# Final node phases of a four-layer graph kernel: one chunk per turn in place of lockstep groups of four

### Which function is being tuned?

```python
# layer 2 (batch norm folded to a scale s3 and a shift t3, statistics known by then)
x = _layernorm(x + relu(s3 * (x @ L2_gnn_W) + t3))            # the third norm
# layer 3 without incoming edges: degree 1, the self loop alone
h = relu(x @ L3_gnn_W1.T + L3_gnn_b1)
x = _layernorm(x + sigmoid(h @ L3_gnn_W2.T + L3_gnn_b2))      # the fourth norm, the output
```

### Which lines change?

`node2` uses the helper `in_turn` on PE, ACT and DVE, which other phases use already. In turn k an engine does each of its steps once, each for the chunk that lies as many turns back as the number beside the step says. The four chunks in flight thus stand at different steps. `h` waits for `relu0` of the chunk that had the slot before, and `relu` on ACT for `y` of it in place of `vec`. The transfers are issued by `run` in place of `run_groups`: the store of chunk k-2, then the load of chunk k+3, then the store of k-1 and so on, one by one in place of four by four. Every instruction on data stays as it was, and so do the buffers and the sizes.

The diff:

```diff
--- before.py
+++ after.py
@@ -116,19 +116,6 @@
             body(i, range(P.slots))
     if P.chunks % P.slots:
         body(P.chunks // P.slots, range(P.chunks % P.slots))
-
-
-def in_groups_ahead(eng, P, first, body):
-
-
-    groups = P.chunks // P.slots
-    assert P.chunks % P.slots == 0
-    for u in range(P.slots):
-        first(0, u)
-    body(0, range(P.slots), True)
-    for i in range(1, groups - 1):
-        body(i, range(P.slots), True)
-    body(groups - 1, range(P.slots), False)
 
 
 def in_turn(eng, P, stages):
@@ -716,7 +703,7 @@
                 def store(i, u):
                     P.wait(sp, "out2", P.at(i, u))
                     yield out.rearrange("(k p t) f -> k p (t f)", p=TILE, t=TILES)[P.at(i, u) + first, :, :], flat(u)
-                run_groups(P, load, store)
+                run(P, load, store)
                 P.all_done(sp)
             node2(P_node2, 0)
 
@@ -1156,31 +1143,31 @@
 
             def node2(P):
                 def h(i, u):
-
                     P.landed(pe, "ld", i, u)
+                    P.free(pe, "relu0", i, u)
                     one(at_bank(P, u, 0), M["wl2"], P.B["in0"][:, u, :]).then_inc(P.s("h"), 1)
 
-                def body(i, us, more):
-                    for u in us:
-
-                        P.free(pe, "out2", i, u)
-                        P.wait(pe, "vec", P.at(i, u))
-                        one(at_bank(P, u, 1), C[:, :], P.B["b"][:, u, :]).then_inc(P.s("y"), 1)
-                    for u in us:
-                        variance(P, i, u, 0, buf="d")
-                    for u in us:
-                        P.wait(pe, "out", P.at(i, u))
-                        one(at_bank(P, u, 0), M["w31"], P.B["o0"][:, u, :]).then_inc(P.s("hid"), 1)
-                    for u in us:
-                        P.wait(pe, "relu0", P.at(i, u))
-                        one(at_bank(P, u, 1), M["w32"], P.B["a"][:, u, :]).then_inc(P.s("g"), 1)
-                    if more:
-                        for u in us:
-                            h(i + 1, u)
-                    for u in us:
-                        P.wait(pe, "add", P.at(i, u))
-                        centred_rows(P, u, 1, "o0").then_inc(P.s("row"), 1)
-                in_groups_ahead(pe, P, h, body)
+                def var(i, u):
+                    variance(P, i, u, 0, buf="d")
+
+                def g(i, u):
+                    P.wait(pe, "relu0", P.at(i, u))
+                    one(at_bank(P, u, 1), M["w32"], P.B["a"][:, u, :]).then_inc(P.s("g"), 1)
+
+                def rows(i, u):
+                    P.wait(pe, "add", P.at(i, u))
+                    centred_rows(P, u, 1, "o0").then_inc(P.s("row"), 1)
+
+                def y(i, u):
+                    P.free(pe, "out2", i, u)
+                    P.wait(pe, "vec", P.at(i, u))
+                    one(at_bank(P, u, 1), C[:, :], P.B["b"][:, u, :]).then_inc(P.s("y"), 1)
+
+                def hid(i, u):
+                    P.wait(pe, "out", P.at(i, u))
+                    one(at_bank(P, u, 0), M["w31"], P.B["o0"][:, u, :]).then_inc(P.s("hid"), 1)
+
+                in_turn(pe, P, [(0, h), (1, var), (2, g), (3, rows), (0, y), (1, hid)])
                 P.all_done(pe)
             node2(P_node2)
 
@@ -1432,25 +1419,26 @@
             def node2(P):
                 def relu(i, u):
                     P.wait(ac, "h", P.at(i, u))
-                    P.free(ac, "vec", i, u)
+                    P.free(ac, "y", i, u)
                     act(P.B["b"][:, u, :], at_bank(P, u, 0), ACT.Relu, scale=K["s3"], bias=K["t3"]).then_inc(P.s("act"), 1)
 
-                def body(i, us, more):
-                    for u in us:
-                        square(P, i, u, 1, 0.0, "d")
-                    for u in us:
-                        rstd(P, i, u, 0, "h")
-                    for u in us:
-                        P.wait(ac, "z", P.at(i, u))
-                        sigmoid(P, i, u, "e")
-                    if more:
-                        for u in us:
-                            relu(i + 1, u)
-                    for u in us:
-                        row_square(P, i, u, 1)
-                    for u in us:
-                        row_root(P, i, u)
-                in_groups_ahead(ac, P, relu, body)
+                def root(i, u):
+                    rstd(P, i, u, 0, "h")
+
+                def sig(i, u):
+                    P.wait(ac, "z", P.at(i, u))
+                    sigmoid(P, i, u, "e")
+
+                def sq2(i, u):
+                    row_square(P, i, u, 1)
+
+                def root2(i, u):
+                    row_root(P, i, u)
+
+                def sq(i, u):
+                    square(P, i, u, 1, 0.0, "d")
+
+                in_turn(ac, P, [(0, relu), (1, root), (3, sq2), (2, sig), (0, sq), (3, root2)])
                 P.all_done(ac)
             node2(P_node2)
 
@@ -2021,31 +2009,33 @@
                     P.wait(dv, "act", P.at(i, u))
                     tt(P.B["b"][:, u, :], P.B["b"][:, u, :], P.B["in0"][:, u, :], ALU.add).then_inc(P.s("vec"), 1)
 
-                def body(i, us, more):
-                    for u in us:
-                        P.wait(dv, "rstd", P.at(i, u))
-                        P.free(dv, "row", i, u)
-                        tt(P.B["o0"][:, u, :], at_bank(P, u, 1), P.B["h"][:, u, :], ALU.mult).then_inc(P.s("out"), 1)
-                    for u in us:
-                        P.wait(dv, "hid", P.at(i, u))
-                        P.free(dv, "g", i, u)
-                        v.tensor_scalar(P.B["a"][:, u, :], at_bank(P, u, 0), K["b31"], 0.0, ALU.add, ALU.max).then_inc(P.s("relu0"), 1)
-                    for u in us:
-                        P.wait(dv, "g", P.at(i, u))
-                        v.tensor_scalar(P.B["e"][:, u, :], at_bank(P, u, 1), K["b32"], -LIMIT, ALU.add, ALU.max)\
-                         .then_inc(P.s("z"), 1)
-                    for u in us:
-                        P.wait(dv, "sig", P.at(i, u))
-                        tt(P.B["o0"][:, u, :], P.B["e"][:, u, :], P.B["o0"][:, u, :], ALU.add).then_inc(P.s("add"), 1)
-                    if more:
-                        for u in us:
-                            vec(i + 1, u)
-                    for u in us:
-                        row_sums(P, i, u)
-                    for u in us:
-                        P.stored(dv, "st", i, u)
-                        row_normal(P, i, u, 1)
-                in_groups_ahead(dv, P, vec, body)
+                def out(i, u):
+                    P.wait(dv, "rstd", P.at(i, u))
+                    P.free(dv, "row", i, u)
+                    tt(P.B["o0"][:, u, :], at_bank(P, u, 1), P.B["h"][:, u, :], ALU.mult).then_inc(P.s("out"), 1)
+
+                def relu(i, u):
+                    P.wait(dv, "hid", P.at(i, u))
+                    P.free(dv, "g", i, u)
+                    v.tensor_scalar(P.B["a"][:, u, :], at_bank(P, u, 0), K["b31"], 0.0, ALU.add, ALU.max).then_inc(P.s("relu0"), 1)
+
+                def z(i, u):
+                    P.wait(dv, "g", P.at(i, u))
+                    v.tensor_scalar(P.B["e"][:, u, :], at_bank(P, u, 1), K["b32"], -LIMIT, ALU.add, ALU.max)\
+                     .then_inc(P.s("z"), 1)
+
+                def add(i, u):
+                    P.wait(dv, "sig", P.at(i, u))
+                    tt(P.B["o0"][:, u, :], P.B["e"][:, u, :], P.B["o0"][:, u, :], ALU.add).then_inc(P.s("add"), 1)
+
+                def sums2(i, u):
+                    row_sums(P, i, u)
+
+                def out2(i, u):
+                    P.stored(dv, "st", i, u)
+                    row_normal(P, i, u, 1)
+
+                in_turn(dv, P, [(3, add), (0, vec), (2, z), (1, out), (3, sums2), (1, relu), (3, out2)])
                 P.all_done(dv)
             node2(P_node2)
             clear_carry(5)
```

### What did one profiled run look like?

One profiled execution on the slowest core, in us unless ns is written; L12 is line 12 of the kernel. 1 busy time (PEld: TensorE's weight loads), 2 busy tenths in 40 slices (PEclk: granted clock), 3 DMA queues, 4 the chain that ended last, 5 costly groups with the idle time before them and its releaser, 6 DMA issues.

```text
span 4692.5 us, 34461 instructions
## 1 busy us (share of the span) xinstructions
PE 2701.6 (58%) x8404; PEld 1307.1 (28%) x8404; DVE 2159.6 (46%) x3286; ACT 2006.2 (43%) x3436; POOL 2572.2 (55%) x2014
## 2 busy tenths in 40 slices
PE   4999103545453536550556888668886558887321
PEld 1222001323232213320222222224433334433320
DVE  2333102333323333349644666843466756666641
ACT  2666000121121111138778888056664126666421
POOL 4777778888848868840004881000488128840477
PEclk9999555777775567775777899578987778988555
DMA  4554201222222333434543443353234542321321
GB/s 122 129 129 128 58 3 38 57 65 56 65 62 72 86 86 98 104 98 125 173 132 106 125 125 122 99 184 125 78 76 97 162 129 76 76 73 62 85 60 24
DMA packets 335379, 442.12 MB, mean 94 GB/s; under 512 B 126414, under 2 KB 272623, under 8 KB 334926
## 3 DMA queue, kind: packets, MB, share of 16 engines
q1 hardware_dynamic: 245578, 410.94, 28.8%
q0 software_dynamic: 89600, 28.96, 5.8%
HBM read 255.80 MB, written 213.45 MB: 100 GB/s over the span
## 4 chain that ended last, share of the span: by engine, by line
PE 14%; DVE 14%; ACT 12%; issue 5%; POOL 5%; DMA 4%; SPq 1%; POOLq 0%; DVEq 0%; ACTq 0%
PE bank L881 13%; POOL out L845 5%; DVE bufs L1749 4%; DVE bufs L1754 3%; ACT bufs L1238 3%; ACT bufs L1240 2%; DMA bufs<-rows 2%; ACT bufs L1263 1%; ACT bufs L1265 1%; ACT bufs L1388 1%; ACT bufs L1261 1%; DVE bufs L2032 1%; DVE root_rows L1666 1%; ACT bufs L1390 1%; DMA tab<-rows_out 1%
## 5 line engine op out<-in xcount | busy, mean ns | idle before, releaser
L815 POOL DMA_INDIRECT ring<-tab,idx_slot x1000 | 1317.4, 1317 | 1515.6 <-issue 539.9
L881 PE MATMUL bank<-bufs,mats 128*128 128x500 f32 (+1 forms) x1650 | 724.1, 656 | 212.3 <-DMA bufs<-rows 70.5
L881 PE MATMUL bank<-bufs,C 128*128 128x500 f32 x650 | 467.0, 863 | 269.8 <-DVE bufs L1754 164.3
L1232 ACT ACTIVATE bufs<-bank,cols 128x500 f32<-128x500 f32 x300 | 200.3, 675 | 783.3 <-PE bank L894 504.8
L1659 DVE SCALAR_TENSOR_TENSOR bufs<-bank,cols,bufs 128x500 f32<-128x500 f32 x300 | 221.6, 739 | 659.1 <-ACT bufs L1240 658.1
L864 PE MATMUL bank<-ident,ring 125*128 125x125 f32 x600 | 136.1, 372 | 512.8 <-issue 232.0
L1754 DVE TENSOR_TENSOR bufs<-bufs 128x500 f32<-128x500 f32 x525 | 355.8, 681 | 158.7 <-ACT bufs L1265 87.0
L881 PEld LDWEIGHTS bank<-bufs,mats 128*128 128x128 f32 (+1 forms) x1650 | 249.7, 201 | 565.4 <-issue 349.7
L845 POOL DMA_INDIRECT out<-rows_out,idx_last x200 | 239.5, 1198 | 283.2 <-DMA bufs<-x3d 222.6
L881 PE MATMUL bank<-bufs,J 128*128 128x500 f32 x700 | 337.6, 617 | 43.6 <-ACT bufs L1232 26.4
L1238 ACT ACTIVATE bufs<-bank,cols 128x500 f32<-128x500 f32 x450 | 301.0, 669 | 119.9 <-PE bank L881 104.7
(11 more groups left out here) (219 smaller groups left out, 4357.9 us busy)
## 6 DMA issues: line engine op xcount, KB each, us to landing
x<-bufs SPq DMA_DIRECT2D x250, 250.0 KB
bufs<-x SPq DMA_DIRECT2D x250, 250.0 KB
tab<-rows_out SPq DMA_DIRECT2D x125, 250.0 KB
bufs<-in_xt SPq DMA_DIRECT2D x100, 250.0 KB
out<-rows_out SPq DMA_DIRECT2D x100, 250.0 KB
ring<-tab,idx_slot POOLq DMA_INDIRECT x1000, 3.3
rows<-own SPq DMA_DIRECT2D x50, 250.0 KB
ring<-xr SPq DMA_DIRECT2D x50, 250.0 KB
```

The costliest lines, as they stand in the source:

```text
L815: po.indirect_dma_start(dst[:, place(t), :], None, source, bass.IndirectOffsetOnAxis(ap=index(t), axis=0), bounds_check=bound, oob_is_err= ...
L881: return mm(dst, w, v, start=True, stop=True)
L1232: act(P.B[buf][:, u, :], at_bank(P, u, k), ACT.Square, bias=bias).then_inc(P.s(sq), 1)
```

### How long did it take before?

| | before |
|---|---|
| time, median of 3 runs | 4693.23 us |
| profiled execution: time, span of the core | 4694.2 us, 4692.5 us |
| TensorE clock granted over the span | 0.758 of full |
| busy, PE / DVE / ACT / POOL | 58% / 46% / 43% / 55% |
| Square of a bank, 128x500 (L1232) | 675 ns mean |
| Ln of a bank (L1238), Exp in place (L1240) | 669 ns, 619 ns mean |
| DVE sum of two buffers 128x500 (L1754) | 681 ns mean |
| chain that ended last, by engine | PE 14%, DVE 14%, ACT 12%, issue 5%, POOL 5% |

### What did the forecast say?

A ring of compute steps, about 6.3 us, was to bound the node phases: 98 turns at 6.4 us plus two passages of 26 us give 679 us against 757 us, gaining 78 us. Forecast 4615 us, range 4588 to 4660 us.

### Faster or slower?

The kernel now needs 1.1% less time.

The kernel after the change takes 4639.45 us, the median of four runs (4638.86 to 4644.82), against 4693.21 us before it, measured beside it. The ratio is 0.9887, with a 95% interval of 0.987 to 0.9904: faster by 54 us, or 1.1%. 4615 us had been forecast, with a range of 4588 to 4660 us. The profiled execution has a span of 4643.1 us, and its mean granted clock is 0.768 of full speed.

The account below looks back on a forecast made before the run.

Parts of the forecast that it names:

- the 78 us that were forecast: Gain over both node phases: 679 us after the change against 757 us before.
- The lockstep sets the pace: Node phases before: four-chunk groups start 30.2 us apart, 7.55 us per chunk, each opening with 4.54 us of PE waiting.
- the half clock is on the path: After each group's idle time PE runs at half clock: first eight passes take 6.52 us, against 3.52 us at full clock.
- PE then keeps the full clock: Node phases after the change: PE idles for less than 1 us at a time and should keep full clock.
- A turn is set by a ring of compute steps of 6.3 us: Node phases: output rows, square, sigmoid, next square, roots, output scaling and sum, with hand-overs, take about 6.3 us.
- The ring through the loads: Node phases: loads issued behind stores, 2.25 us from load to first reader, close a ring of similar length to the compute steps.
- 6.4 us per turn: Predicted length of one turn in both node phases, over 31 and 67 turns.
- 679 us forecast: Both node phases after: 31 and 67 turns at 6.4 us, plus twice a chunk's passage of about 26 us.
- 757 us for both phases before: Time taken for the node phases before the change: 256 and 501 us.
- The strongest way to a slower kernel: Node phases: late loads behind waiting stores stall all engines each turn, 7.6 us per turn, about 4733 us; slower: chance 0.05.

### Why the change brought 54 us, and not the 78 us that were forecast

**The main cause of the gain.** The lockstep groups left PE idle for 4.5 us at each group's end, and PE came back at half clock, so that a group of four chunks took 28.8 to 30.2 us. With one chunk per turn the gaps are shorter and the clock mostly stays up (granted 0.95 and 0.98 of full in the node phases, 0.91 and 0.90 before), and four turns take 26.6 us. Of the 54 us, some 43 us came inside the phases and 11 us at their ends, where one store has to land in place of four. Filling the idle 4.5 us of the old kernel with five unused products brought just as much, 4636.9 us against 4639.5 us: its groups became 27.3 us long. So the whole size of the gain can be had from the clock, with the lockstep kept. That both kernels reach the same time does not mean that they are bound alike: the one keeps its group boundaries, the other has a new wait. Without that wait, the new schedule gains 121 us over the kernel before, more than twice what the clock alone gave.

The Trainium skill describes this wavering of the clock in "TensorE: Matmul & The Clock Gate", section "HAM oscillation — how this bites in real kernels": a wait between bursts of products lets the clock drop, and each burst then starts cold. The trace agrees: eight pieces took 6.52 us after the idle 4.54 us and 3.62 us once it was filled.

**The main cause of the shortfall.** The change replaced the wait at the end of a group with a ring through the transfers. The queue issues the store of chunk k-2 and then the load of chunk k+3. The store waits for the row scaling, so the load does too; it then takes 4.8 us to its reader, and this ring of two turns is 13.1 us long. Issuing the load ahead of the store, with nothing else changed, took the kernel from 4639.5 to 4570.4 us: the ring cost 69 us, more than the change gained. With the stores cut to 4 KB and the order left as it was, the kernel took 4567.4 us, so that it is the full store ahead of the load which makes the load late. In the turn looked at packet by packet, the last 40 of the load's 128 packets went 1.28 us behind the others, when the store's were through; the share of busy transfer engines in that pause, 0.32, fits a store that goes through five of 16 engines alone (an inference).

The forecast, point by point:

- *The lockstep sets the pace; the half clock is on the path.* Right, and shown by the unused products in the idle time of the old kernel. The forecast left open how much belongs to the clock; with the idle time filled and the lockstep kept, it is as much as the whole measured gain.
- *PE then keeps the full clock, with gaps under 1 us.* Nearly right for the clock, wrong for the gaps: most pairs of turns hold a wait of 1.5 us and more for a load, and the longest was 2.6 us. The clock was full nearly throughout (0.98 in the second phase), but it fell to half at three places, behind waits of 1.9, 2.1 and 2.6 us. In the kernel with the new schedule and the transfers in fours, 20 of 21 waits of 1.9 to 2.7 us were followed by half clock.
- *A turn is set by a ring of compute steps of 6.3 us.* The ring was the wrong one, and it did not set the pace. That forecast went from the output rows over the sigmoid, the roots, the row scaling and the next sum. With the loads out of the way the chain goes from the sigmoid to the square for the variance, and over PE (variance, `g`, output rows, 2.87 us) back: 5.98 us. Roots and row scaling are beside it.
- *The ring through the loads closes at a similar length, since a load takes 2.25 us to its reader.* This is the step that failed, by the size of one term. The 2.25 us were read at the start of a phase, where no store stands ahead (2.9 us at the same place in the changed kernel). Behind a store it is 4.8 us. With 2.25 us the measured ring of 13.1 us would be 10.5 us long, 5.25 us per turn, and would not have set the pace; so the similar length that the forecast gave it did not follow from its own number. In place of 6.4 us per turn, the kernel has 6.64 us in the second phase; over 98 turns such a difference is 23 us, and the phases took 701.6 us against 679 us forecast.
- *757 us for both phases before.* That was too much by 13 us, since the first window ran on into the wait for the last stores and what follows it, by 17 us, and the second began 6 us late; from first product to last row scaling it is 744.3 us. About as much, 11 us, came back at the ends, where one store has to land in place of four. These two errors cancel, so that the whole miss lies in the turns.
- *The strongest way to a slower kernel: loads behind stores that stall each turn, 7.6 us per turn.* The mechanism was the one that came, in 61 of 68 turns, but at 6.64 us. It was priced as a side case, and it was the main one.

That 4639 us lies inside the forecast range of 4588 to 4660 us is in part luck. With the compute steps alone in charge, as forecast, the kernel takes 4570 us, which is below that range: their ring was set too long, 6.3 us in place of 5.98 us. The loads, whose ring was set too short, then added 69 us. The two errors pull in opposite directions.

The Trainium skill says in "DMA: Bandwidth & Descriptors", section "Queues, rings and completion order", that each transfer engine takes the descriptors of a queue in ring order. The trace agrees: a load issued 0.33 us after a 250 KB store reached its reader 4.8 us later, and behind a store of 4 KB its bytes had moved after 2.3 us.

What stays open: why the clock fell behind nearly every wait of about 2.4 us in the kernel with transfers in fours, and in the change as it is behind waits of 1.9, 2.1 and 2.6 us but not behind others of 2.2 and 2.4 us, was not tried. Nor was a store that spreads over more transfer engines, or a step less in the compute ring of 5.98 us with the load out of the way.

### What carries over to other kernels?

When a schedule moves from groups to one piece per turn, the order of the transfers changes with it, and a load behind a store that waits for a late step joins that step's ring: divide the length of that ring by the number of turns it spans, and take the load's time from a place where a store stands ahead of it. Issue the load first where its buffer is already free: this made no load faster here, but it gave each a turn more. And where PE runs at half clock after each wait, a few products into a free bank tell in one run how much of a change's gain is the clock.

### What was not expected of the hardware?

- A load of 250 KB took 4.8 us to its reader behind a store of 250 KB, and 5.6 us where three more loads were issued right behind it; the first load of a phase took 2.25 us before the change and 2.9 us after it. A store of 4 KB in its place took 72 us off the kernel over 100 chunks.
- The 125 packets of a 250 KB store took 3.4 us from the first to the last. Behind a store of 4 KB, the 128 packets of a load of the same size took 1.3 us. While the store's went alone, 0.32 of the transfer engines' time was busy.
- Five products per group that compute nothing, some 4.4 us of PE time each group, made the kernel faster by 54.5 us (ratio 0.9888, 0.9871 to 0.9904).
- After an idle time of 2.4 us the next 14 pieces on PE took 5.34 us in place of 3.67 us, though other waits of 2.2 and 2.4 us were followed by full clock.
